# A decoder layer's experts: gate and up products of two blocks formed as seven submatrix products

**Profiler page.** One profiled execution on the slowest core, in us unless ns is written; L12 is line 12 of the kernel. 1 busy time (PEld: TensorE's weight loads), 2 busy tenths in 40 slices (PEclk: granted clock), 3 DMA queues, 4 the chain that ended last, 5 costly groups with the idle time before them and its releaser, 6 DMA issues.

```text
span 2624.7 us, 34030 instructions
## 1 busy us (share of the span) xinstructions
PE 2495.4 (95%) x13064; PEld 1900.0 (72%) x13064; DVE 1243.7 (47%) x1966; ACT 876.1 (33%) x1451; POOL 413.1 (16%) x375
## 2 busy tenths in 40 slices
PE   7999997999988999998799999999989999999999
PEld 6888874666665555654688888888868888888887
DVE  5555535777744545554533333333344434343434
ACT  3555565767622333342312121212122121212111
POOL 1444452343330223223000000000000000000000
PEclk9999997999986999999899999999989999999999
DMA  6655545766445444441400000000150000000001
GB/s 191 174 133 134 130 101 139 213 185 192 138 134 131 119 126 112 110 170 69 148 27 26 27 25 27 25 27 25 38 181 25 24 24 24 24 24 24 24 24 64
DMA packets 87962, 233.57 MB, mean 89 GB/s; under 512 B 11728, under 2 KB 16592, under 8 KB 76880
## 3 DMA queue, kind: packets, MB, share of 16 engines
q1 hardware_dynamic: 87600, 231.88, 30.2%
q10 hardware_dynamic: 256, 0.26, 0.0%
HBM read 137.67 MB, written 67.11 MB: 78 GB/s over the span
## 4 chain that ended last, share of the span: by engine, by line
PE 50%; DMA 1%; DVE 0%; issue 0%; ACT 0%; SPq 0%; DVEq 0%
PE ex_pg L2101 33%; PE ex_pd L2116 17%; DMA stage<-x_scratch 1%; PE ex_pg L2076 1%; DVE ex_x L2029 0%; ACT ex_x L1941 0%; DMA ex_lower<-in_lower 0%; DVE ex_h L1979 0%; DVE ex_s_g L1979 0%; DVE ex_w L1972 0%; PE ex_pd L2086 0%; DVE ex_acc L2022 0%; DVE ex_r_w L2033 0%; ACT ex_r_w L1944 0%; DVE ex_lt L1984 0%
## 5 line engine op out<-in xcount | busy, mean ns | idle before, releaser
L2101 PE MATMUL ex_pg<-ex_x,ex_w 128*128 128x512 f32 x3840 | 885.8, 390 | 3.3 <-DVE ex_lt L1984 3.3
L2101 PEld LDWEIGHTS ex_pg<-ex_x,ex_w 128*128 128x128 f32 x3840 | 723.6, 188 | 153.9 <-issue 3.5
L2116 PE MATMUL ex_pd<-ex_w,ex_ht 128*128 128x512 f32 x1920 | 446.6, 389 | 0.0
L2050 DVE TENSOR_TENSOR ex_h<-ex_s_g,ex_pg 128x512 f32<-128x512 f32 x160 | 110.0, 687 | 648.9 <-PE ex_pg L2101 648.1
L2116 PEld LDWEIGHTS ex_pd<-ex_w,ex_ht 128*128 128x128 f32 x1920 | 360.5, 188 | 74.7
L1957 ACT ACTIVATE ex_s_g<-ex_pg 128x512 f32<-128x512 f32 x160 | 95.8, 599 | 748.8 <-PE ex_pg L2101 748.7
L2022 DVE SCALAR_TENSOR_TENSOR ex_acc<-ex_pd,ex_share,ex_acc 128x512 f32<-128x512 f32 x320 | 234.4, 748 | 90.3 <-PE ex_pd L2116 84.9
L372 POOL TENSOR_TENSOR pr_ks_sum<-pr_ks_sum,pr_kp 128x512 f32<-128x512 f32 x128 | 165.0, 1290 | 168.4 <-DVE pr_kp L495 156.8
L578 PE MATMUL pr_pj<-pr_xt,pr_w 128*128 128x512 f32 x768 | 187.3, 402 | 1.4 <-DVE pr_xt L466 1.4
L578 PEld LDWEIGHTS pr_pj<-pr_xt,pr_w 128*128 128x128 f32 x768 | 147.3, 195 | 32.4 <-DVE pr_xt L466 1.8
L1960 ACT CAST ex_ht<-ex_h 128x512 fp32r<-128x512 f32 x160 | 98.7, 617 | 181.4 <-DVE ex_h L2050 181.4
(11 more groups left out here) (169 smaller groups left out, 2680.6 us busy)
## 6 DMA issues: line engine op xcount, KB each, us to landing
stage<-in_units SPq DMA_DIRECT2D x21, 1536.0 KB, 6.4
qk<-pr_kq SPq DMA_DIRECT2D x192, 128.0 KB, 2.4
qk<-q_scratch SPq DMA_DIRECT2D x96, 256.0 KB, 4.8
cr_q<-xq_scratch SPq DMA_DIRECT2D x96, 256.0 KB, 5.4
q_scratch<-pr_kq SPq DMA_DIRECT2D x128, 128.0 KB, 2.3
xq_scratch<-li_xq SPq DMA_DIRECT2D x32, 512.0 KB, 3.4
x_scratch<-cr_x SPq DMA_DIRECT2D x16, 1024.0 KB, 4.0
pr_x<-in_x SPq DMA_DIRECT2D x8, 1024.0 KB, 5.6
```

The source lines that it names most:

```text
L2050: nc.vector.tensor_tensor(h[:, f], s_g[:, f], pg[2 * f + 1][:], ALU.mult).then_inc(h_set, 1)
L2101: mm = nc.tensor.matmul(pg[2 * f + which][:], w[:, slot, sp_, col:col + P], x3[:, m, k, c * TB:(c + 1) * TB], start=(n == 0), stop=(n == 3 ...
L2116: mm = nc.tensor.matmul(pd[t][:], ht[:, s % 2, sp_, f, t * P:(t + 1) * P], w[:, slot, m, WD + f * D:WD + (f + 1) * D], start=(n == 0), sto ...
```

**Starting point.**

| | us |
|---|---|
| median of 3 runs | 2626.76 |
| lowest and highest | 2624.22, 2630.77 |
| the profiled execution | 2626.68 |
| its span | 2624.7 |
| TensorE matmul busy | 2495.4 (95%) |
| VectorE busy | 1243.7 (47%) |
| ScalarE busy | 876.1 (33%) |
| GpSimd busy | 413.1 (16%) |

**Computes.**

```python
x = x + linear_attention(layernorm(x))          # (2, 2048, 512), float32
x = x + cross_attention(layernorm(x), ctx)      # 154 keys
# experts: 8 routed ones, the best 6 of each token, and a shared one
scores = softmax(x @ router_w)                  # 8 columns
topk_w, topk_idx = top_k(scores, 6)
g = einsum('td,edf->etf', x, w_gate)            # d = 512, f = 256
u = einsum('td,edf->etf', x, w_up)
f_all = einsum('etf,efd->ted', silu(g) * u, w_down)
y = sum(take_along_axis(f_all, topk_idx) * topk_w) + silu(x @ ws_gate) * (x @ ws_up) @ ws_down
x = x + y
```

**Patch.** A step is now one unit and two blocks (a half of a batch): 4 halves of 10 steps. The 256 gate and 256 up columns of a unit are taken in two phases of 128 each (`f`). In a phase the inner dimension of 512 is cut in two and the outputs are gate and up of the first and second block: a product of two 2×2 block matrices, formed as seven products of sums (Strassen's form), each of 6 matmuls with an inner dimension of 256. Sums of tokens (VectorE) and weights (GpSimd) are made ahead; sums of products are partly made by adding in a PSUM bank that is not cleared after ScalarE has copied it, partly by VectorE. The down products of the step before stand between the seven. GpSimd also takes the low parts of the weights and one of the two products with the silu; the steps are unrolled. The router's product is now one float32 matmul for each inner block of 128, and from the second half on it stands in the third step from the end of the half before. The loads of weights are in three parts.

```diff
+    HALVES = NB * BLK // 2
+    STEPS = HALVES * UNITS
+    MULS = 7
+    BANK = (0, 2, 1, 0, 1, 0, 0)
+    FRESH = (0, 1, 2)
+    TILES = 2 * TT
...
+        tokens = (b11, b21, t_a[:], t_b[:], b22, b12, b21)
...
             @block.gpsimd
             def _(pool):
+                def weight_sums(n, f):
+                    a11, a12, a21, a22 = [a_rows(f, row, half) for row in range(2) for half in range(2)]
+                    s1, s2, s4, s3 = [sums[:, k] for k in range(4)]
+                    at = 4 * (FT * n + f)
+                    if n:
+                        pool.wait_ge(w_in[f], 16 * n)
+                    if n or f:
+
+                        pool.wait_ge(w_lo, done(n, f, -1))
+                    nc.gpsimd.tensor_tensor(s1, a21, a22, ALU.add).then_inc(sum_set, 1)
+                    pool.wait_ge(sum_set, at + 1)
+                    nc.gpsimd.tensor_tensor(s2, s1, a11, ALU.subtract).then_inc(sum_set, 1)
+                    pool.wait_ge(sum_set, at + 2)
+                    nc.gpsimd.tensor_tensor(s4, a12, s2, ALU.subtract).then_inc(sum_set, 1)
+                    nc.gpsimd.tensor_tensor(s3, a11, a21, ALU.subtract).then_inc(sum_set, 1)
+                    pool.wait_ge(sum_set, at + 4)
+
+                def weights_low(n, f):
...
+                    for j in range(MULS):
+                        pool.wait_ge(w_hi, done(n, f, j))
+                        nc.gpsimd.tensor_tensor(wg[:, f, j, LO], sources[j], wg[:, f, j, HI].bitcast(F32), ALU.subtract)\
+                            .then_inc(w_lo, 1)
...
+                def product(n, f):
+                    pool.wait_ge(silu1, FT * n + f + 1)
+                    pool.wait_ge(up1, FT * n + f + 1)
...
+                    nc.gpsimd.tensor_tensor(h[:, f, 1], g[:, f, 1], up[:], ALU.mult).then_inc(h1_set, 1)
...
+                for n in range(STEPS):
+                    weight_sums(n, 1)
+                    weights_low(n, 1)
+                    down_low(n)
+                    product(n, 0)
+                    if n + 1 < STEPS:
+                        weight_sums(n + 1, 0)
+                        weights_low(n + 1, 0)
+                    product(n, 1)
             @block.scalar
...
+                def take(n, f, j, dst, taken, read):
+
+                    act.wait_ge(mul, done(n, f, j))
+                    if n or f:
+                        act.wait_ge(read, FT * n + f)
+                    nc.scalar.copy(dst[:], pg[f][BANK[j]][:]).then_inc(taken, 1)
...
+                def phase(n, f):
...
+                    for j in range(2 if fetch else 0):
+                        weight_high(*following, j)
+                    if live:
+                        take(n, f, 0, m0, m0_set, gate0)
...
+                    if live:
+                        silu(n, f, 0)
...
+                        take(n, f, 2, m2, m2_set, up1)
...
+                        take(n, f, 3, m03, m03_set, gate1)
...
             @block.vector
...
+                def first_gate(n, f):
+                    dve.wait_ge(mul, done(n, f, 1))
+                    dve.wait_ge(m0_set, FT * n + f + 1)
+                    nc.vector.tensor_tensor(g[:, f, 0], pg[f][2][:], m0[:], ALU.add).then_inc(gate0, 1)
...
+                    nc.vector.tensor_tensor(g[:, f, 1], pg[f][1][:], m03[:], ALU.add).then_inc(gate1, 1)
...
+                def second_up(n, f):
+                    if n or f:
+                        dve.wait_ge(h1_set, FT * n + f)
+                    dve.wait_ge(mul, done(n, f, 5))
+                    dve.wait_ge(m2_set, FT * n + f + 1)
+                    nc.vector.tensor_tensor(up[:], pg[f][0][:], m2[:], ALU.add).then_inc(up1, 1)
+
+                def product(n, f):
+                    dve.wait_ge(mul, done(n, f, 6))
+                    dve.wait_ge(silu0, FT * n + f + 1)
+                    nc.vector.tensor_tensor(h[:, f, 0], g[:, f, 0], pg[f][0][:], ALU.mult).then_inc(h0_set, 1)
...
             @block.tensor
...
+                def product(n, f, j):
+                    if FIRST(n) and f == 0:
+                        pe.wait_ge(x_lo, MULS * (n // UNITS) + j + 1)
+                    if n == 0 and f == 0:
+                        pe.wait_ge(w_lo, j + 1)
+                    elif j == 0:
+                        pe.wait_ge(w_lo, done(n, f, MULS - 1))
+                    if n and j in FRESH:
+
+                        pe.wait_ge((h0_set, gate0, gate1)[j], FT * (n - 1) + f + 1)
+                    if j in (3, 4, 5, 6):
+                        pe.wait_ge({3: m0_set, 4: m2_set, 5: m03_set, 6: up1}[j], FT * n + f + 1)
+                    k = 0
+                    for c in range(2):
+                        for s, m in PASSES:
+                            mm = nc.tensor.matmul(pg[f][BANK[j]][:], wg[:, f, j, s, c * P:(c + 1) * P],
+                                                  xb[:, j, m, c * TB:(c + 1) * TB], start=(k == 0 and j in FRESH),
+                                                  stop=(k == 5), skip_group_check=True)
+                            k += 1
+                    mm.then_inc(mul, 1)
+
+                def down(n, i):
+                    k, t = 1 - i // TT, i % TT
...
+                    if t == 0:
+                        pe.wait_ge(ht_lo, 4 * n + 4 - 2 * k)
+                    bank_free("D", n, i)
...
+                logits(0, 0)
+                logits(0, 1)
+                for n in range(STEPS + 1):
+                    for f in range(FT):
+
+                        for j in range(MULS):
+                            if n < STEPS:
+                                product(n, f, j)
+                            if n and 2 <= j < 6:
+                                down(n - 1, TT * f + j - 2)
+                        if n == 0 and f == 0:
+                            turn_logits(0)
+                        if n in ROUTER and f == 0:
+                            logits(ROUTER[n], 0)
+                            logits(ROUTER[n], 1)
+                        if n in ROUTER and f:
+                            turn_logits(ROUTER[n])
```

More of the change, by code:

```diff
@@ L86, in x3_part @@
     return x3_dram[n // per][:, n % per * X3_PART:(n % per + 1) * X3_PART]
[L89 to L113, removed]
 def constants():
@@ L1311, in _ @@
                         sp.wait_ge(k_in, 16 * K_DMAS * NB)
-                        sp.dma_start(stage[:, 0:UNIT], a["units"][0]).then_inc(next_in, 16)
+                        for part in range(FT):
+                            sp.dma_start(unit_slot(stage, part).rearrange("p (c n) -> p c n", n=P),
+                                         unit_part(a["units"], 0, part)).then_inc(next_in, 16)
+                        sp.dma_start(unit_slot(stage, FT), unit_part(a["units"], 0, FT)).then_inc(next_in, 16)
                         sp.wait_ge(v_set, 2 * NB)
@@ L1829, in experts, with done @@
 def experts(nc, a, NB, BLK, x2_dram, x3_dram, out_bat, ident, stage):
-    NT = BLK * TT
-    WG, WU, WD = 0, C * FE, 2 * C * FE
+    HALVES = NB * BLK // 2
[4 more added lines that the diff above has]
+    TILES = 2 * TT
+    HT_ORDER = {(0, 1): 0, (1, 1): 1, (0, 0): 2, (1, 0): 3}
+    ROUTER = {UNITS * h - 3: h for h in range(1, HALVES)}
+    FIRST = lambda n: n < STEPS and n % UNITS == 0
+    JOBS = [("LG", 0, 0), ("LG", 0, 1)]
+    for n in range(STEPS + 1):
+        for f in range(FT):
+            JOBS += [("D", n - 1, TT * f + i) for i in range(TT)] if n else []
+            if n == 0 and f == 0:
+                JOBS += [("LT", 0, 0)]
+            if n in ROUTER:
+                JOBS += [("LG", ROUTER[n], 0), ("LG", ROUTER[n], 1)] if f == 0 else [("LT", ROUTER[n], 0)]
+    POS = {key: n for n, key in enumerate(JOBS)}
+    def done(n, f, j):
+        return 2 * MULS * n + MULS * f + j + 1
     with ExitStack() as ctx:
@@ L1877, in experts, with bank_of, a_rows @@
[L1877 to L1880, removed]
+        d_raw = unit_slot(stage, FT)
+        b11, b21, b12 = [x3_slot(stage, n) for n in range(X3_SLOTS)]
+        b22 = x_last[:]
+        tokens = (b11, b21, t_a[:], t_b[:], b22, b12, b21)
+        def bank_of(*key):
+            return pd[POS[key] % 2]
+        def a_rows(f, row, half):
+            first = (2 * row + half) * 2 * P
+            return unit_slot(stage, f)[:, first:first + 2 * P]
@@ L1884, in _, with load_part, load_tokens @@
             def _(sp):
+                def load_part(n, part, landed):
+                    sp.dma_start(unit_slot(stage, part).rearrange("p (c n) -> p c n", n=P) if part < FT
+                                 else unit_slot(stage, part), unit_part(a["units"], n % UNITS, part)).then_inc(landed, 16)
+                def load_tokens(half):
+                    sp.wait_ge(x_lo, MULS * half)
+                    for n in range(X3_SLOTS):
+                        sp.dma_start(x3_slot(stage, n), x3_part(x3_dram, 4 * half + n)).then_inc(x_in, 16)
+                    sp.dma_start(x_last[:], x3_part(x3_dram, 4 * half + X3_SLOTS)).then_inc(x_in, 16)
@@ new lines, in load_acc, with store @@
+                def load_acc(half, k):
```

(300 more changed lines are left out.)

293 lines of the change are left out of this document (105 added, 188 removed).

**Predicted.** TensorE was taken as the bound; matmuls, loading, first step, later routers, short waits and end summed to 1,265 us for the stage, 107 us less than 1,372. Forecast 2,520 us, range 2,498 to 2,565 us.

**Effect.** The kernel now needs 3.8% less time.

| | before | after |
|---|---|---|
| median, us | 2625.9 (4 runs) | 2527.8 (4 runs, 2524.06 to 2531.09) |
| ratio after/before | | 0.9623, 95% interval 0.9604 to 0.9642 |
| span of the profiled execution, us | 2624.7 | 2526.6 |

A forecast was written before the change was run, and what follows sets the result against it.

The forecast's parts named there:

- 5,280 matmuls: In the expert stage after the change: gate, up and down matmuls, down from 5,760, forecast at 1,200 us.
- loading: In the expert stage: time for loading outside the matmuls, forecast at 3 us.
- unfilled first step: At the start of the expert stage: time of a first step not filled with matmuls, forecast at about 15 us.
- three later routers: In the expert stage: the routers after the first, estimated at about 10 us each.
- short waits at half changes and in phases: In the expert stage: brief waits at changes of half and inside phases, forecast at 10 us.
- end: At the close of the expert stage: forecast at 7 us.
- The matmuls saved are all on the path: Expert steps: 480 fewer matmuls at 0.227 us, 109 us less, provided the other engines keep up.
- The other engines keep up: Expert steps of 30 us: GpSimd needs 21 us, ScalarE at most 19 us, VectorE 14 us.
- The way to a slower end: GpSimd's chain: 28 waits of 0.45 us make steps 34 us, kernel 2,680 us; slower by over 0.3% got 0.05.
- The seventh product's wait: In each phase: the last product waits for one VectorE sum behind one down product of 1.4 us, called tight.

**Why the kernel got faster, and why the prediction of it held but for 8 us.**

**Main cause: 480 fewer matmuls in a stage that TensorE bounds.** Steps of a unit and two blocks went from 144 to 132 matmuls, and a steady step takes 29.92 us with TensorE busy in all of it at full granted clock, 0.2267 us each, 108.8 us less in all. With one of the seven products issued twice the new kernel took 2626.4 us, the time of the kernel before (ratio 1.0004, 0.9994 to 1.0015). With six of the 48 gate and up matmuls of a unit and block left out the old kernel took 2516.3 us, 110.1 us less. The arrangement around the seven products thus brings nothing by itself; at the smaller count it costs 11.5 us (2527.8 against 2516.3), and it earns its place by making that count possible.

Point by point, in us of the stage (1252.5 to the end):

| term | predicted | measured |
|---|---|---|
| 5,280 matmuls | 1200 | 1197 |
| loading | 3 | 5.0 |
| first router's product | not in the sum | 9.0 |
| unfilled first step | 15 | 16.8 |
| three later routers | 30 | 22.7 (3 × 7.55) |
| short waits at half changes and in phases | 10 | 18.4 |
| end | 7 | 5.5 |
| sum | 1265 | 1274 |

- *The matmuls saved are all on the path, 109 us.* Right: leaving as many out of the old kernel brought 110.1 us. The new kernel as a whole kept 98.1 of them.
- *The other engines keep up: GpSimd 21 us of a step of 30, ScalarE at most 19, VectorE 14.* Right: 22.5, 13.5 and 14.8 us. With the low parts of the gate and up weights formed twice, some 10.5 us more of GpSimd's time a step, the kernel took 2700.5 us (one run), 4.3 us more a step, so GpSimd had a margin of some 6 us and no more.
- *The way to a slower end: GpSimd's chain waits 28 times 0.45 us, a step takes 34 us and the kernel 2,680.* It did not happen: instead of 12.6 us GpSimd waited 2.1 us a step for ScalarE (10.4 us in five steps, in the groups below). The run with the low parts formed twice shows that a GpSimd chain longer than the step would have cost what was feared.
- *The seventh product's wait for one sum of VectorE is tight.* In steady steps it costs nothing. Behind the first step TensorE waited for that sum six times, 4.7 us in all, near the routers and half changes, where VectorE's queue is longer.
- *Loading 3 us, first step 15 us, later routers 10 us each.* The first step is near: the 39.9 us from the end of the first router's product to 1306.4 us hold 102 matmuls, 23.1 us, which leaves 16.8, some 1.6 of them by a lower granted clock at its end. The 9.0 us of the first router's product stood in no term, which is the step that failed; its float32 matmuls ran at a granted clock of 0.78. The three later routers gave 7 us back, being 7.55 us each.
- *Short waits of 10 us.* Mis-sized: 18.4 us. Of them 5.3, 6.2 and 5.3 us lie between a router and the step after the half change, 1.4 us before the last down products. Most come from the order of VectorE's queue: the routing chain of 4.3 us stands ahead of the hidden product, whose input had been ready since before the chain began, and the sums and low parts of the next half's tokens stand around it. With further matmuls left out (a step of 27.2 us) the first of these losses is 11.1 us, with one of the seven products issued twice (32.6 us) it is 3.7 us.

Together the misses come to 9 us of 1274, so the time was 2527.8 us where 2,520 was forecast. That it came so close is in part luck: some terms were too small by 21 us in all (first router, waits, loading, first step), others too large by 12 (later routers, matmuls, end).

One effect behind these was not foreseen: an operation got longer for its neighbour. The low part of the hidden values takes two tiles in SBUF; the same operation, 128x512, took 689 ns on VectorE in the kernel before, where GpSimd was idle, and 924 ns in the steady steps after. Groups by line in the five steady steps (columns of part 5):

```profile
L2217 DVE TENSOR_TENSOR ex_ht<-ex_h,ex_ht 128x512 fp32r<-128x512 f32 x20 | 18.5, 924 | 0.0
...
L2201 DVE TENSOR_TENSOR ex_g<-ex_pg,ex_m 128x512 f32<-128x512 f32 x10 | 6.9, 692 | 6.6 <-PE ex_pg L2365 6.6
```

```profile
L1975 POOL TENSOR_TENSOR ex_wg<-ex_sums,ex_wg 128x256 fp32r<-128x256 f32 x40 | 33.5, 851 | 10.4 <-ACT ex_wg L2015 10.4
...
L1982 POOL TENSOR_TENSOR ex_wd<-stage,ex_wd 128x512 fp32r<-128x512 f32 x10 | 15.0, 1521 | 0.0
```

The same operation inside the new kernel shows both: behind the second router, while GpSimd had nothing running (1524.40 to 1527.78 us), one took 0.69 us; 8 us later, beside GpSimd's low parts of the down weights, one took 1.70 us (timeline):

```profile
1524.46 0.69 DVE L2217 TENSOR_TENSOR ex_ht<-ex_h,ex_ht 128x512 fp32r<-128x512 f32 x1
...
1531.36 2.56 POOL L1982 TENSOR_TENSOR ex_wd<-stage,ex_wd 128x512 fp32r<-128x512 f32 x2
...
1532.76 1.70 DVE L2217 TENSOR_TENSOR ex_ht<-ex_h,ex_ht 128x512 fp32r<-128x512 f32 x1
```

Operations with one input in PSUM kept their 0.69 us (L2201), and GpSimd's low parts of the down weights (128x512) took 1.52 us where 1.29 us was forecast; its product of the same shape stayed at 1.29. The Trainium skill, "SBUF — State Buffer", section "Who interferes with whom", says that a VectorE instruction with two SBUF inputs contends with a GpSimd instruction that reads SBUF, and one with at most one such input does not, outside VectorE's two-port modes; the trace agrees, with 924 against 692 ns. In the steady steps it cost no time, since TensorE covers it. Near the router and the half change such operations lie on the chain: the low part of 1.70 us, and a token sum of 1.69 us (128x1024, where a low part of that size took 1.22 us in the kernel before). How much of the 18.4 us of waits is due to this was not measured.

**What to carry to other kernels.**

In a stage where TensorE has no idle time, count the matmuls on the path times the measured rate: a cut of them pays in the steady steps in full as long as every other engine's work per step, read from like operations, stays under the new step (here 22.5 us of 29.9). Then look for what stands outside the steady step, one-off chains (a router, a change of tokens) in an engine's queue ahead of something that TensorE waits for, because the shorter the step the less of them is covered: 3.7, 5.3 and 11.1 us were lost around a router and the change of tokens at steps of 32.6, 29.9 and 27.2 us. And to learn whether an arrangement or a count gave the time, give the count back in the new kernel and take it away in the old one.

**What the runs showed of the hardware.**

- Operations with two inputs in SBUF, on VectorE and GpSimd at once, lengthen each other: on VectorE from 689 ns in the kernel before, with GpSimd idle, to a mean of 924 ns and up to 1.70 us (128x512); on GpSimd from 727 to 851 ns (128x256) and from 1.29 to 1.52 us (128x512). With a PSUM input on VectorE, 692 ns, nothing changed.
- A float32 router product of 8 matmuls with 8 output rows and 512 columns, recorded as 16, takes 6.96 us at full granted clock and 9.03 us at 0.78; 6.96 us are 0.87 us a matmul, against 0.2267 us for one of the three passes of a split product.
